# Self-attention's tail by batch entry beside its loop, the cross-attention's query parts stacked by VectorE and GpSimd, and row slots between the halves of the logits

## The diff under test

- The self-attention's tail is done for each batch entry by itself: for entry 0 (transposes, projection, sum, statistics, norm) inside the loop's last iterations, for entry 1 after it. The cross-attention's query projection, split and gather are also by entry; entry 1's are placed between the first row slots.
- The gather of a query's parts is shared: VectorE copies the first of four groups of heads, GpSimd the other three. The spread takes two heads at a time.
- In the cross-attention 18 row slots (before: 24) run ahead of the loop, on other banks; maxima are in groups of 4 heads (before: 8), negated by ScalarE and split by GpSimd. Inside the loop up to three rows go in an iteration, placed before and between the two halves of the next logits.
- In the state-space block the small DMAs of the quads use two semaphores in place of four, and the third and fourth quad wait for the first and second to have landed.

The core of the diff:

```diff
@@ -322,26 +321,37 @@
         ORDER = ([(0, 0), (0, 1), (1, 0), (1, 1), (2, 0), (3, 0), (2, 1), (3, 1)]
                  + [(q, i) for i in (2, 3) for q in range(4)])
 
-        QUADS = ([(0, 0, 1), (0, 0, 2), (0, 0, 3), (0, 1, 1), (1, 0, 1), (0, 2, 1), (1, 1, 1), (1, 2, 1)]
-                 + [(0, 1, 2), (0, 2, 2)] + [(1, i, 2) for i in range(PARTS)]
-                 + [(0, 1, 3), (0, 2, 3)] + [(1, i, 3) for i in range(PARTS)]
-                 + [(kind, i, 0) for kind in range(2) for i in range(PARTS)])
-
-        QUAD_SEMS = ("first_quads", "second_quads", "late_quads", "third_quads")
+        QUADS = ([(0, 0, 1), (0, 0, 2), (0, 1, 1), (0, 1, 2), (1, 0, 1), (0, 2, 1), (1, 1, 1), (1, 2, 1)]
+                 + [(0, 2, 2)] + [(1, i, 2) for i in range(PARTS)]
+                 + [(kind, i, q) for q in (3, 0) for kind in range(2) for i in range(PARTS)])
+
...
-        AHEAD = {"a": 24, "x": 24}
+        GROUP = {"a": 8, "x": 4}
+        AHEAD = {"a": 24, "x": 18}
+        FIRST_BANKS = {"a": (0, 1, 2, 3), "x": (6, 7, 2, 3)}
...
+        def later_slots(L):
+
+            slots, m, last = [], AHEAD[L], groups(L)
+            k = sum(kind == "max" for kind, _ in first_slots(L))
+            for n in range(B * (H // 4) * KEYS[L] // P):
+                ready = k < last and (k + 1) * row_steps(L) <= m
+                if L == "a" and ready:
+                    slots.append((n, ("max", k)))
+                rate = 3 if L == "x" and not ready else 2
+                for i in range(m, min(m + rate, last * row_steps(L))):
+                    slots.append((n, ("row", i)))
+                m += rate
+                if L == "x" and ready:
+                    slots.append((n, ("max", k)))
+                k += ready
             return slots
...
+        TURNED = {"a": 9, "x": 19}
+
+        BESIDE = {"a": {"aT": 11, "y": 12}, "x": {"aT": 20, "y": 21, "xT": 24, "router": 25}}
+
+        TAIL = {"a": ((6, 7), (0, 1)), "x": ((6, 7), (6, 7))}
+
+        def spreads_x(m):
+
+            if m < 0:
+                return [0, 1]
+            return [m - 2] if 8 <= m < AHEAD["x"] else [2 + m // 2] if m % 2 else []
+
+        SECOND = {"xT": 1, "q": 3, "parts": 5}
 
         block = ctx.enter_context(nc.Block())
 
...
             for kind, i, q in QUADS:
+                name, turn = QUAD_SEMS[q]
+                if turn == 2:
+                    sp.wait_ge(S[name], 16 * 2 * PARTS)
                 sp.wait_ge(S["dx_parts" if kind else "delta_parts"], i + 1)
                 sp.dma_start(quads[32 * i:32 * i + 32, kind, q, :], dparts[32 * q:32 * q + 32, kind, i, :]
-                             ).then_inc(S[QUAD_SEMS[q]], 16)
...
+                             ).then_inc(S[name], 16)
...
+            def gather_fours(b, fs):
+
+                cols = slice(b * T, (b + 1) * T)
+                pool.wait_ge(S["x_q_parts"], PARTS * (b + 1))
+                for f in fs:
+                    for i in range(PARTS):
+                        nc.gpsimd.tensor_copy(fours[32 * i:32 * i + 32, f, cols],
+                                              parts1["qx"][32 * f:32 * f + 32, i, cols]
+                                              ).then_inc(S["x_fours_pool"], 1)
+                        pool.wait_ge(S["x_fours_pool"], PARTS * (3 * b + f - 1) + i + 1)
+
+            root("post3_0")
+            gather_fours(0, (1,))
+            root("post3_1")
+            gather_fours(0, (2, 3))
+            pool.wait_ge(norm_out, normed_tiles("post3_1"))
             nc.gpsimd.tensor_tensor(resid[:], x[:], rv4("bo1"), ALU.add).then_inc(S["res_ready"], 1)
+
+            def minus_parts(k):
+
+                m, done = k % 2, S["x_nm_done"]
+                src, parts = nm[0:GROUP["x"], m, :], nmp[0:GROUP["x"], m, :, :]
+                pool.wait_ge(S["x_nm_ps"], k + 1)
+                if k >= 2:
+                    pool.wait_ge(S[f"x_nm_stack{m}"], 16 * PARTS * (k // 2))
+                nc.gpsimd.tensor_copy(parts[:, 0, :], src).then_inc(done, 1)
+                pool.wait_ge(done, PARTS * k + 1)
+                link(nc.gpsimd.tensor_tensor(src, src, parts[:, 0, :], ALU.subtract))
+                nc.gpsimd.tensor_copy(parts[:, 1, :], src).then_inc(done, 1)
+                pool.wait_ge(done, PARTS * k + 2)
+                nc.gpsimd.tensor_tensor(parts[:, 2, :], src, parts[:, 1, :], ALU.subtract
+                                        ).then_inc(done, 1)
+
+            pool.wait_ge(S["res_ready"], 5)
+            gather_fours(1, (1, 2, 3))
+            for k in range(groups("x")):
+                minus_parts(k)
...
+            def spread_x(n, bank):
+
+                b, h = divmod(2 * n, H)
+                act.wait_ge(S["x_spread_ps"], n + 1)
+                nc.scalar.activation(qs[:, h:h + 2, b * T:(b + 1) * T],
+                                     ps[:, bank, :].rearrange("p (h t) -> p h t", h=2), ACT.Copy
+                                     ).then_inc(S["x_spread"], 1)
+
+            def minus_max(k, bank):
+
+                act.wait_ge(S["x_mT_ps"], k + 1)
+                if k >= 2:
+                    act.wait_ge(S["x_nm_done"], PARTS * (k - 1))
+                nc.scalar.activation(nm[0:GROUP["x"], k % 2, :], ps[0:GROUP["x"], bank, 0:T], ACT.Copy,
+                                     scale=-1.0).then_inc(S["x_nm_ps"], 1)
...
+            def a_summed(b):
+
+                dve.wait_ge(S["a_y_ps"], b + 1)
+                dve.wait_ge(S["res_ready"], 4)
+                link(nc.vector.tensor_tensor(half(summed, b), ps[:, TAIL["a"][b][1], 0:T],
+                                             half(resid, b), ALU.add))
+                statistics(f"post3_{b}", summed[:, 2 * b:2 * b + 2, :])
+
+            def a_scaled(b):
+
+                scaled(f"post3_{b}", summed[:, 2 * b:2 * b + 2, :], x[:, 2 * b:2 * b + 2, :])
+
+            def attend_a():
+
+                for n in [None, *range(B * (H // 4) * KEYS["a"] // P)]:
+                    for (kind, i), bank in slots_beside("a", n):
+                        if kind == "row":
+                            row_max("a", i, bank)
+                        else:
+                            minus_max(i, bank)
+                    if n is None:
+                        continue
+                    if n == BESIDE["a"]["y"] + 1:
+                        a_summed(0)
+                    if n == B * (H // 4) * KEYS["a"] // P - 1:
+                        a_scaled(0)
+                    kept("a", n)
+                    if n == TURNED["a"]:
+                        normed_rows("a", 0, 1.0)
+                normed_rows("a", 1, 1.0)
+
+            def query_parts(b):
+
+                cols = slice(b * T, (b + 1) * T)
+                dve.wait_ge(S["qk_ps"], 7 + b)
+                split(ps[:, TAIL["a"][b][1], 0:T], [parts1["qx"][:, i, cols] for i in range(3)],
+                      cv[:, 0, cols], S["x_q_parts"], PARTS * b, ALU.add, v("bq"))
+                dve.wait_ge(S["x_q_parts"], PARTS * (b + 1))
+                gather_fours("x", (0,), cols)
+
+            def attend_x(factor):
+
+                for (kind, i), bank in slots_beside("x", None):
+                    if kind == "row":
+                        row_max("x", i, bank)
+                        if i == SECOND["xT"]:
+                            a_scaled(1)
+                        if i == SECOND["parts"]:
+                            query_parts(1)
+                for n in range(B * (H // 4) * KEYS["x"] // P):
+                    for (kind, i), bank in slots_beside("x", n):
+                        if kind == "row":
+                            row_max("x", i, bank)
+                    kept("x", n)
+                    if n == TURNED["x"]:
+                        normed_rows("x", 0, factor)
+                    if n == BESIDE["x"]["y"]:
                         x_normed(0)
-                    if L == "x" and n == BESIDE["router"] + 2:
+                    if n == BESIDE["x"]["router"] + 2:
                         scored(0)
-                if L == "x":
-                    grouped(0)
-                normed_rows(1)
+                grouped(0)
+                normed_rows("x", 1, factor)
 
...
+            def spread_x(n, bank):
+
+                b, u = divmod(n, H // 2)
+                f, i = divmod(u, 2)
+                if f:
+                    pe.wait_ge(S["x_fours_pool"], PARTS * (3 * b + f))
+                else:
+                    pe.wait_ge(S["x_fours"], b + 1)
+                for r in range(2):
+                    ins = mm(ps[:, bank, r * T:(r + 1) * T], sel_s[:, 2 * i + r, :],
+                             fours[:, f, b * T:(b + 1) * T])
+                ins.then_inc(S["x_spread_ps"], 1)
...
-                logits(0)
+                used("a", first_in("a", range(4)))
+                logits("a", 0)
                 for n in range(total):
...
-                        attended_cols(0)
-                    if L == "x" and n == BESIDE["y"]:
-                        attended_rows(0)
```

(275 more changed lines are left out.)

333 lines of the change are left out of this document (113 added, 220 removed).

## What the kernel has to compute

```python
x = _layernorm(x + _L1_attn_ref(x, ...))    # self-attention, 256 keys
x = _layernorm(x + _L1_xattn_ref(x, ctx, ctx, mask, ...))
# inside _L1_xattn_ref
q = jnp.einsum('bse,ehd->bhsd', query, Wq) + bq[:, None, :]
k = jnp.einsum('bse,ehd->bhsd', key_, Wk) + bk[:, None, :]
logits = jnp.einsum('bhsd,bhtd->bhst', q, k)
logits = jnp.where(mask[:, None, :, :], jnp.float32(-100000000.0), logits)
score = jax.nn.softmax(logits, axis=-1)
attn = jnp.einsum('bhst,bhtd->bhsd', score, v) / jnp.sqrt(jnp.float32(D_HEAD))
```

## Where the time went without the edit

| | us |
|---|---|
| median of 3 runs | 485.38 |
| the profiled execution's own time | 486.05 |
| its span | 484.2 |
| PE busy | 426.3 (88%) |
| DVE busy | 304.9 (63%) |
| ACT busy | 206.0 (43%) |
| POOL busy | 143.4 (30%) |

### Profiler output for the unedited kernel

One profiled execution on the slowest core, in us unless ns is written; L12 is line 12 of the kernel. 1 busy time (PEld: TensorE's weight loads), 2 busy tenths in 40 slices (PEclk: granted clock), 3 DMA queues, 4 the chain that ended last, 5 costly groups with the idle time before them and its releaser, 6 DMA issues.

```text
span 484.2 us, 7494 instructions
## 1 busy us (share of the span) xinstructions
PE 426.3 (88%) x2868; PEld 270.2 (56%) x2868; DVE 304.9 (63%) x708; ACT 206.0 (43%) x267; POOL 143.4 (30%) x137
## 2 busy tenths in 40 slices
PE   5898999999999997889999878698677999987984
PEld 5675635445554565757678355344434445656874
DVE  4789976686666764316112587953697877338754
ACT  1775713333333321153324297573154445546320
POOL 3226647777777764100202100000200000005111
PEclk9989999999999999899999887999999999999998
DMA  8612000000041111600530520000000000010000
GB/s 309 262 43 66 1 1 1 1 1 1 0 173 45 45 45 41 220 9 1 115 53 18 67 35 3 2 4 0 1 0 3 2 2 1 2 35 1 1 1 22
DMA packets 8079, 19.78 MB, mean 41 GB/s; under 512 B 1958, under 2 KB 3974, under 8 KB 7526
## 3 DMA queue, kind: packets, MB, share of 16 engines
q1 hardware_dynamic: 8044, 19.30, 13.6%
HBM read 17.26 MB, written 1.15 MB: 38 GB/s over the span
## 4 chain that ended last, share of the span: by engine, by line
PE 63%; DVE 21%; issue 5%; POOL 5%; ACT 4%; DMA 1%; SPq 0%; DVEq 0%; POOLq 0%; ACTq 0%
PE ps L1377 61%; DVE ps L1174 3%; DVE mx_a L1178 2%; DVE big L987 2%; POOL big L588 2%; ACT big L767 1%; DVE ps L982 1%; PE ps L1389 1%; POOL rstd L525 1%; DVE big L1059 1%; POOL big L595 1%; PE ps L1762 1%; DMA ident<-in_ident 1%; DVE big L1336 1%; DVE big L1050 1%
## 5 line engine op out<-in xcount | busy, mean ns | idle before, releaser
L1377 PE MATMUL ps<-big,late 128*32 128x256 f32 (+4 forms) x800 | 101.0, 382 | 11.4 <-DVE mid L908 4.9
L1377 PEld LDWEIGHTS ps<-big,late 128*32 128x32 f32 (+3 forms) x800 | 38.9, 117 | 52.0 <-issue 22.0
L793 ACT ACTIVATE big<-ps 128x1024 f32<-128x1024 f32 x48 | 48.9, 1023 | 40.9 <-PE ps L1377 40.4
L1377 PE MATMUL ps<-late,big 128*128 128x128 f32 (+1 forms) x448 | 64.1, 275 | 2.5 <-DVE mx_x L1174 2.2
L523 POOL TENSOR_SCALAR vareps<-meanvar 128x4 f32<-128x4 f32 (+2 forms) x11 | 2.5, 231 | 198.3 <-DVE meanvar L885 194.6
L731 ACT ACTIVATE big<-ps 128x1024 f32<-128x1024 f32 x32 | 32.8, 1024 | 65.2 <-PE ps L1377 61.0
L1377 PEld LDWEIGHTS ps<-late,big 128*128 128x128 f32 (+1 forms) x448 | 44.7, 152 | 25.8 <-issue 21.0
L588 POOL TENSOR_TENSOR big<-big 128x512 f32<-128x512 f32 x32 | 41.0, 1282 | 28.1 <-DVE big L1059 28.1
L1174 DVE CUSTOM_DVE_ANT_0 ps<-ps,big 128x512 f32<-128x512 f32 x64 | 42.6, 719 | 10.0 <-PE ps L1377 9.9
L1059 DVE TENSOR_SCALAR big<-big 128x1024 f32<-128x1024 f32 x32 | 27.6, 864 | 33.3 <-ACT big L731 33.3
L1377 PE MATMUL ps<-ident 128*128 128x128 f32 x232 | 29.8, 290 | 5.7 <-DMA ident<-in_ident 5.7
(11 more groups left out here) (255 smaller groups left out, 691.2 us busy)
## 6 DMA issues: line engine op xcount, KB each, us to landing
attn_w<-in_w_x SPq DMA_DIRECT2D x1, 2560.0 KB, 12.9
big<-parts_kx SPq DMA_DIRECT2D x18, 128.0 KB
late<-in_w_up SPq DMA_DIRECT2D x1, 2048.0 KB, 8.5
late<-in_w_dn SPq DMA_DIRECT2D x4, 512.0 KB, 4.0
attn_w<-in_w_up SPq DMA_DIRECT2D x1, 1024.0 KB, 7.5
attn_w<-in_w_dn SPq DMA_DIRECT2D x1, 1024.0 KB, 9.5
big<-mid SPq DMA_DIRECT2D x24, 32.0 KB, 1.8
parts_kx<-ctx_r SPq DMA_DIRECT2D x1, 768.0 KB, 3.3
```

What stands on the lines that cost most here:

```text
L793: nc.scalar.activation(ex1[:, n % 3, :].rearrange("p (r n) -> p r n", r=2), ps[:, 2 * (n % 2):2 * (n % 2) + 2, :], ACT.Exp, scale=scale).t ...
L1377: return nc.tensor.matmul(o, lhsT, rhs, start=start, stop=stop, skip_group_check=shared)
```

## Forecast, written ahead of the run

Three limits in turn: a 17.9 us serial chain, VectorE full with row maxima, TensorE full in the loop but waiting for VectorE. Savings of about 9.5, 1 and 2 us sum to 12.5: 485.4 - 12.5 = 473 us, between 467 and 480.

## Timing with the edit

Faster: a run takes 1.6% less time than it did.

| | before, us | after, us |
|---|---|---|
| median of the runs | 485.31 | 477.30 |
| span of the profiled execution | 484.2 | 475.7 |
| last transposes of maxima in the self-attention | 318.55 | 318.50 |
| first row maximum of the cross-attention | 350.84 | 340.69 |
| its first logits with keys on the partitions | 366.82 | 358.50 |

The ratio of the runs is 0.9844, with a 95% interval from 0.9813 to 0.9875: 8.0 us, faster by 1.6%, inside the range of the prediction and short of its 473 us. One of the four executions of the kernel before took 1610.92 us and the others 483.60 to 485.38; without it their median is 485.25. Up to the self-attention's loop the two profiles run alike (318.55 and 318.50); at the three points behind it the changed kernel is 10.15, 8.32 and 8.15 us ahead, and 8.5 us at the end.

A forecast was written before the change was run, and what follows sets the result against it.

The forecast's parts named there:

- the term for the chain: Between self-attention's last matmuls and cross-attention's first row maximum: 7.5 us stay of 17.9 us, the maximum comes about 9.5 us earlier.
- the row slots ahead of the loop: Cross-attention, ahead of its loop: six rows fewer save about 3.9 us of VectorE, entry 1's work costs 2.8, leaving 1 us.
- the loop: Cross-attention's loop: six more row matmuls cost TensorE about 1.3 us, three waits of about 1.2 us go, saving about 2 us.
- The way to the other side: GpSimd's copies and small operations come too late, waiting DMAs delay the scan: about 490 us; chance of slower 0.05.

## Looking back

### Why the prediction was right, and where its sum missed

The forecast was 473 us, between 467 and 480, with a chance of 0.70 for faster by over 2% and of 0.25 for within 2%; measured were 477.3 us, faster by 1.6%, so the less likely of these two came. The direction and the main mechanism were right. Two of the terms were wrong by 5 us together, both on the same side, and the term for the chain was 0.65 us too small.

**The main cause: a serial chain was shortened.** Before, 17.9 us passed from the self-attention's last matmuls to the cross-attention's first row maximum, with every engine partly idle; now it is 6.9, the self-attention's loop ends 0.9 us later, and the first row maximum comes 10.15 us earlier. The prediction had 9.5. With entry 0's projection, sum and norm put behind the loop again, the first row maximum came 4.5 us later and the kernel took 481.95 us in place of 477.3. The other 5.6 us at this point come from working on half of the columns, from sharing the copies and from the smaller spread together; with all copies on VectorE the first row maximum came 0.9 us later. The smaller groups of maxima, GpSimd's split and the 18 slots ahead of the loop were not tried alone.

**Mis-sized: the row slots ahead of the loop.** For the stage from the first row maximum to the loop's first logits, the prediction put six slots fewer at -3.9 us and entry 1's norm, split and copies at +2.8, a gain of about 1 us. The stage grew from 15.98 to 17.81 us. The prediction counted VectorE's work alone. While VectorE works on entry 1's split, TensorE waits 2.59 us for a maximum; right behind it the granted clock is 0.64 and 0.51 in two stages of 2 us, and the matmuls of these 4 us hold VectorE up. With that wait filled by ten matmuls of the identity the clock stayed at 1.00 and the stage took 16.30 us, so 1.5 of the missing 2.8 us are the clock; the kernel's time stayed the same (476.95 us), and in its profile the clock was down in a later block instead. Part of the rest, by the trace, is a wait of VectorE for TensorE of 0.97 us before its third row maximum, where TensorE first waits for entry 1's norm (1.3 us) and transposes it; the last 0.3 us are open.

**Mis-sized: the loop.** For the cross-attention's loop the prediction took off three of TensorE's waits for VectorE's split of maxima, about 1.2 us each, and put 1.3 us of row matmuls on: -2 us. The loop went from 64.52 to 64.69 us. Only two of the waits stood in the loop ahead of a row, 2.1 us together, since the last group has no row behind it; TensorE's idle time fell by 1.49 us, and its work grew by 1.66, as groups of four heads also need more transposes of maxima (14 matmuls where there were 6).

**The way to the other side was not taken.** The prediction's way to about 490 us was that GpSimd's small copies and splits come too late and that the reordered DMAs delay the state-space block. From the self-attention's last transposes of maxima to the end of the cross-attention's loop no wait of TensorE's in the trace is for GpSimd, and with all copies on VectorE the kernel took 481.44 us, 4.1 more. The state-space block with its reordered DMAs did not hold up what follows: GpSimd's fill ahead of the self-attention starts at 263.19 us where it started at 262.99.

**Not seen in the prediction: what the order inside the loop carries.** Three rows in an iteration need the row slots between the halves of the logits. With all slots behind both halves the kernel took 490.66 us, 13.4 more than the changed kernel and 1.4% slower than the kernel before, with TensorE waiting about 0.6 us for a row maximum in 17 iterations.

### What to carry to other kernels

A serial tail between two full loops is worth at most what the chain of waits shows for it (here 17.9 us became 6.9, and 8.0 were left at the end); half of it by batch entry can run beside the loop ahead, and the small copies left on the chain can go to an idle engine. When the next stage is sized, count what the inserted work does to the engine that waits for it: a wait of TensorE can cost again, in its clock, behind its end (here 1.5 us). Where an in-order engine fills few banks that another drains, put other work between two fills.

### What the runs showed of the hardware

- A gap filled to hold the clock up gave 1.5 us where it was and nothing in the whole time: in that profile the clock was 0.72 in a later stage that had 1.00 without the filling, although TensorE's waits just ahead of it were the same (1.5 and 1.0 us).
- The length of one wait did not tell by itself whether the clock falls. With all copies on VectorE a wait of 2.08 us, up to 342.17, was followed by 0.76 in the stage of 341 to 346; in the kernel before a wait of 2.17 us, up to the first logits at 366.82, was followed by 1.00 throughout the loop:

```profile
366.82 0.39 PE L1377 MATMUL ps<-late,big 128*128 128x256 bf16 x2 [2.17 <-DVE mx_x L1174]
```

- VectorE's copies of 32 partitions by 256 bf16 took 333 ns on average where GpSimd copied from and to the same tiles, and 218 ns with GpSimd out of it. Of entry 1's three copies the first, begun before GpSimd's, took 0.21 us, the next two 0.34 and 0.44. The Trainium skill ("SBUF — State Buffer", Who interferes with whom) states that a VectorE copy in a two-port mode and a GpSimd instruction exclude each other on shared ports, the later one waiting. The direction agrees, and the mean delay of 115 ns is well under a whole copy of GpSimd's (395 ns); that these copies ran in such a mode no run here shows.
